# A ring of ten loaded blocks and interleaved steps in the routed layers, ones rows by DMA and paired head loads in the attention

**Profile.** The page is one execution under the profiler, slowest core; times in us unless marked ns, Lnnn a source line. Parts: engine busy times, 40 slices in busy tenths (PEclk is TensorE's granted clock), DMA queues, the critical chain, the costliest instruction groups (busy, mean ns, idle before and its releaser), DMA issues.

```text
span 2942.1 us, 46938 instructions
## 1 busy us (share of the span) xinstructions
PE 2148.7 (73%) x11683; PEld 1240.1 (42%) x11683; DVE 1930.1 (66%) x3880; ACT 1137.5 (39%) x1904; POOL 1247.7 (42%) x1378
## 2 busy tenths in 40 slices
PE   2559957489787799999995269553899996346763
PEld 1347724367544233333331269531344442336662
DVE  3844454645536688888886424367899996786662
ACT  1324533244533155555553034321344444124441
POOL 5310020300202288888885563434455554553134
PEclk9879978799888699999996589766899999566565
DMA  3554310744303511121114233224122223312232
GB/s 84 207 140 114 80 59 12 272 113 115 99 0 127 182 40 40 40 49 40 40 38 139 81 99 98 64 85 171 35 59 55 54 59 77 101 49 83 80 90 72
DMA packets 225859, 253.31 MB, mean 86 GB/s; under 512 B 33255, under 2 KB 159240, under 8 KB 225228
## 3 DMA queue, kind: packets, MB, share of 16 engines
q1 hardware_dynamic: 216492, 232.68, 27.2%
q0 software_dynamic: 9216, 18.89, 2.4%
HBM read 128.31 MB, written 122.32 MB: 85 GB/s over the span
## 4 chain that ended last, share of the span: by engine, by line
PE 39%; DVE 18%; issue 12%; SPq 9%; POOL 8%; DMA 6%; ACT 3%; DVEq 1%; POOLq 1%; ACTq 1%; PEldq 0%
PE bank L1148 6%; PE bank L1078 6%; PE bank L1142 5%; PE bank L1114 4%; SPq L937 4%; PE bank L1842 3%; DVE work L1253 2%; DMA work<-rows_scr 2%; DVE work L459 2%; POOL rows_scr L1700 2%; PE bank L1441 2%; POOL work L651 2%; PE bank L1448 2%; POOL work L1709 2%; DVE work L434 2%
## 5 line engine op out<-in xcount | busy, mean ns | idle before, releaser
L1206 ACT ACTIVATE work<-bank 128x1024 f32<-128x1024 f32 (+2 forms) x704 | 522.1, 742 | 661.3 <-PE bank L1114 343.5
L1253 DVE TENSOR_REDUCE work<-bank 128x1 f32<-128x512 f32 (+1 forms) x896 | 529.9, 626 | 80.1 <-PE bank L1078 58.8
L908 POOL TENSOR_TENSOR r_work<-work 128x1024 fp32r<-128x1024 f32 (+4 forms) x256 | 425.0, 1660 | 239.4 <-ACT work L1206 239.0
L1078 PE MATMUL bank<-work 96*128 96x512 bf16 (+1 forms) x896 | 334.8, 377 | 57.8 <-DMA work<-v_scr 46.6
L908 DVE TENSOR_TENSOR r_work<-work 128x1024 fp32r<-128x1024 f32 (+3 forms) x256 | 296.4, 1158 | 21.2 <-ACT work L1206 19.8
L1142 PE MATMUL bank<-work 128*64 128x512 bf16 (+1 forms) x896 | 276.8, 378 | 27.7 <-ACT work L1219 22.7
L1148 PE MATMUL bank<-r_work,vr_all 128*64 128x512 f32 (+1 forms) x896 | 296.9, 401 | 0.0
L1114 PE MATMUL bank<-work 99*128 99x512 bf16 (+1 forms) x896 | 269.2, 362 | 0.5 <-ACT work L1206 0.5
L1709 POOL DMA_INDIRECT work<-made_scr,work x128 | 126.5, 988 | 279.7 <-DMA made_scr<-work 193.5
L1250 DVE TENSOR_REDUCE work<-bank 96x4 f32<-96x512 f32 x192 | 131.7, 687 | 154.9 <-PE bank L1073 149.1
L651 POOL TENSOR_TENSOR work<-work 128x352 bf16<-128x352 f32 (+2 forms) x80 | 90.6, 1132 | 266.3 <-DVE work L778 266.3
(11 more groups left out here) (258 smaller groups left out, 4400.2 us busy)
## 6 DMA issues: line engine op xcount, KB each, us to landing
z_scr<-work SPq DMA_DIRECT2D x384, 64.0 KB, 1.9
work<-z_scr SPq DMA_DIRECT2D x96, 256.0 KB, 4.0
work<-k_stack SPq DMA_DIRECT2D x64, 222.0 KB
work<-q_stack SPq DMA_DIRECT2D x64, 216.0 KB
work<-rows_scr SPq DMA_DIRECT2D x108, 128.0 KB, 2.3
made_scr<-work SPq DMA_DIRECT2D x108, 128.0 KB, 1.8
work<-q_stack SPq DMA_DIRECT2D x64, 192.0 KB
work<-k_stack SPq DMA_DIRECT2D x64, 192.0 KB
```

The lines of the kernel that those rows point to most:

```text
L908: eng.tensor_tensor(R["rest"][t % 4][:, lo:T], R["p"][t % 4][:, lo:T], R["high"][t % 4][:, lo:T], ALU.subtract).then_inc(S[name], 1)
L1078: last = pe.matmul(o[:, 0:w], R["q"][0:sr, j, t * P:(t + 1) * P], R["k"][0:sr, j, k0:k0 + w], start=True, stop=True)
L1206: act.activation(o, x, ACT.Exp, scale=SCALE).then_inc(S["exp"], 1)
L1253: ins = v.tensor_reduce(R["mh"][:, j % 4, t, k0 // CH:k0 // CH + 1], o[:, 0:w], AX_X, ALU.max)
```

**Timings so far.**

| | before |
|---|---|
| median of 3 runs | 2949.19 us |
| profiled execution, its own time | 2943.78 us |
| its span | 2942.1 us |
| TensorE (PE) busy | 2148.7 us, 73% |
| VectorE (DVE) busy | 1930.1 us, 66% |
| ScalarE (ACT) busy | 1137.5 us, 39% |
| GpSimd (POOL) busy | 1247.7 us, 42% |
| mean granted clock of TensorE | 0.837 |

**Reference program.**

```python
# windowed attention (2 layers): 8 heads of 16, keys t-16..t+16, masked
scores = einsum('bthd,btwhd->bhtw', q, kg) / sqrt(D)
scores = where(mvalid, scores, -1e9)
out = einsum('bhtw,btwhd->bthd', softmax(scores), vg)
# full and causal attention: softmax(q k^T * scale) v over 1024 keys

# first routed layer, 8 experts, top 2
h = gelu(xf @ W1[e].T);  out += gates[:, e] * (h @ W2[e].T)

# second routed layer, 16 experts, top 2, and a shared expert
g = clip(h[..., ::2], -gate_clamp, gate_clamp)
u = clip(h[..., 1::2], -up_clamp, up_clamp)
te = g * sigmoid(g * alpha) * gate_scale * (u + up_shift)
y = sum over the two experts of weight * (te @ expert_w2 + expert_b2)
```

**Patch.** The ring of loaded blocks has ten places in place of six; it now lies over the gate's buffers, which are dead by then. In the second routed layer VectorE's four steps are ordered gate clip of the next block, gated product of this one, up clip of the next, last product of this one, and ScalarE copies the expert's weights ahead of the sigmoid. In the attention, one row set of ones is written to memory once and loaded into all slots by one DMA a tensor, the large fills and SyncE's wait for the fills are gone, the windowed heads are loaded in pairs, and the queue sends the first rows of maxima after the loads of four slots (three in the full and causal calls).

```diff
-        RING_IN, RING_OUT, RING_GOT = 6, 3, 4
+        RING_IN, RING_OUT, RING_GOT = 10, 3, 4
+        turn_rows = ga_all[:, 0:RING_IN * 2 * P].rearrange("p (n q d) -> p n q d", n=RING_IN, q=2)
 ... (swi_act: the copy of the weights to sw_w(i) now ahead of the sigmoid)
 (swi_dve)
-                    clip(n, e)
+                    clip_gate(n, e)
+                if 0 <= s < total:
+                    gated(s, before)
+                if 0 <= n < total:
+                    clip_up(n, e)
                 if 0 <= s < total:
                     product(s, before)
 (em_dve, em_sp_mask)
+            v.memset(em_ones.bitcast(F32), TWO_ONES).then_inc(EM["mask_rows"], 1)
+            sp.dma_start(k_ones, em_ones).then_inc(EM["mask_out"], 16)
 (attn_sp)
+            def load(i, j):
+                n = g["pair"]
+                u, s = g["slots"] * i + j, load_sem(S, g, j)
+                for name, stack, width in (("q", q_stack, g["nq"]), ("k", k_stack, g["nk"])):
+                    sp.dma_start(R[name][0:STACK, j:j + n, :],
+                                 stack[bass.ds(u * HD, n * HD), :, 0:width].rearrange(
+                                     "(n d) s t -> (d s) n t", n=n)).then_inc(s, 16)
                 if g["mode"] == "window":
+                    sp.dma_start(R["k"][STACK:STACK + 3, j:j + n, :],
+                                 spread(k_mask[bass.ds(i, 1), :, 0:g["nk"]].rearrange("b r t -> (b r) t"), n)
+                                 ).then_inc(s, 16)
+                sp.dma_start(R["vc"][:, j:j + n, :, :].rearrange("p n t d -> p n (t d)"),
+                             v_flat[bass.ds(u, n), :, 0:g["nt"] * HD].rearrange("u p x -> p u x")).then_inc(s, 16)
+            def spread(rows, n):
+                return rows.unsqueeze(1).broadcast_to([rows.shape[0], n, rows.shape[1]])
...
-            sp.wait_ge(S["init"], at(2 * (g["before"]["calls"] + l + 1)))
-            sp.wait_ge(S["init_k"], at(g["before"]["init"] + (l + 1) * g["fills"]))
-            for j in range(g["slots"]):
-                load(0, j, True)
+            for name, lo in (("q", STACK), ("k", g["score_rows"]))[0 if g["mode"] == "window" else 1:]:
+                sp.dma_start(R[name][lo:lo + 3, :, :], spread(k_ones[:, 0:R[name].shape[2]], g["slots"])
+                             ).then_inc(S["ones"], 16)
+            load(0, 0)
+            if g["pair"] == 1:
+                load(0, 1)
+            load(0, 2)
             row(0, 0)
             if not g["late"]:
                 row(0, 1)
+            for j in range(4 if g["pair"] == 2 else 3, g["slots"], g["pair"]):
+                load(0, j)
 (in the loop)
-                    sp.wait_ge(S["pv"], at(step_no(g, l, i, j + 1, 0)))
-                    load(i + 1, j)
+                    if (j + 1) % g["pair"] == 0:
+                        sp.wait_ge(S["pv"], at(step_no(g, l, i, j + 1, 0)))
+                        load(i + 1, j + 1 - g["pair"])
 (attn_pool, attn_dve: the fills of the ones rows are gone; attn_pe waits for S["ones"] at its start
  and for S["init_k"] ahead of its loop)
```

More of the change, by code:

```diff
@@ L92, in geometries @@
     out = {}
-    before = dict(calls=0, mx=0, red=0, sc=0, items=0, qk=0, chain=0, init=0, oev=0, stores=0, z=0, rest_v=0, rest_p=0, rest_n=0)
+    before = dict(calls=0, mx=0, red=0, sc=0, items=0, qk=0, chain=0, init=0, ones=0, oev=0, stores=0, z=0, rest_v=0, rest_p=0, rest_n=0)
     for mode, calls in (("window", LAYERS), ("full", 1), ("causal", 1)):
@@ L102, in geometries @@
         g["loads"] = 4 if mode == "window" else 3
+        g["pair"] = 2 if mode == "window" else 1
         g["rest"] = {"window": "nnn", "full": REST_FULL, "causal": REST_CAUSAL}[mode]
@@ L110, in geometries @@
         g["late"], g["turn"] = mode == "full", {"window": 1, "full": 0, "causal": 6}[mode]
-        g["fills"] = 3 if mode == "window" else 2
+        g["fills"] = 2 if mode == "window" else 1
+        g["ones"] = 2 if mode == "window" else 1
         before["calls"] += calls
         before["init"] += calls * g["fills"]
+        before["ones"] += calls * g["ones"]
         before["stores"] += calls * (B // 2) * g["stores"]
@@ L173, in build @@
         k_mask = scratch("k_mask", (B, 3, 1184), BF16)
+        k_ones = scratch("k_ones", (3, 1184), BF16)
         v_scr = scratch("v_scr", (B, H, P, 12 * HD))
@@ L287, in build @@
         em_mr = [take([3, 1184], BF16) for _ in range(B)]
+        em_ones = take([1184], BF16, 3)
         def em_batches(eng, body):
@@ L299, in em_sp_mask @@
         def em_sp_mask(sp):
+            sp.wait_ge(EM["mask_rows"], at(1))
+            sp.dma_start(k_ones, em_ones).then_inc(EM["mask_out"], 16)
             for b in range(B):
-                sp.wait_ge(EM["mask_rows"], at(3 * (b + 1) + 1))
+                sp.wait_ge(EM["mask_rows"], at(3 * (b + 1) + 2))
                 sp.dma_start(k_mask[b:b + 1, :, :], em_mr[b][0:1, :, :]).then_inc(EM["mask_out"], 16)
-            sp.wait_ge(EM["mask_out"], at(B, 16))
+            sp.wait_ge(EM["mask_out"], at(B + 1, 16))
         def em_pool(pool):
@@ L355, in em_dve @@
             m.then_inc(EM["mask_rows"], 1)
-            v.wait_ge(EM["mask_rows"], at(1))
+            v.wait_ge(EM["mask_rows"], at(2))
             for b in range(B):
@@ L846, in build, with load_sem @@
                     "pv", "oev", "chain"]
-        AT_DMA = ["load0", "load1", "load2", "load3", "row0", "row1", "row2", "row3", "z0", "z1"]
+        AT_DMA = ["load0", "load1", "load2", "load3", "row0", "row1", "row2", "row3", "z0", "z1", "ones"]
         def slot_sem(S, kind, j):
-            return {"load": [S["load0"], S["load1"], S["load2"], S["load3"]], "row": [S["row0"], S["row1"], S["row2"], S["row3"]],
+            return {"row": [S["row0"], S["row1"], S["row2"], S["row3"]],
                     "z": [S["z0"], S["z1"]]}[kind][j % (2 if kind == "z" else 4)]
+        def load_sem(S, g, j):
+            return [S["load0"], S["load1"], S["load2"], S["load3"]][j // g["pair"]]
         def scrambled(scr):
@@ L862, in loads_before, with loads_in @@
         def loads_before(g):
-            return sum(GEO[m]["loads"] * n * (U // 4) for m, n in (("window", LAYERS), ("full", 1), ("causal", 1))
+            return sum(GEO[m]["loads"] * n * (U // GEO[m]["slots"]) for m, n in
+                       (("window", LAYERS), ("full", 1), ("causal", 1))
                        if GEO[m]["before"]["calls"] < g["before"]["calls"])
-        def loads_in(g, l, i, j):
-            return at(loads_before(g) + g["loads"] * (l * (U // 4) + i * (g["slots"] // 4) + j // 4 + 1), 16)
+        def loads_in(g, l, i):
+            return at(loads_before(g) + g["loads"] * (l * (U // g["slots"]) + i + 1), 16)
         def rows_in(g, l, i, j):
@@ L912, in attn_sp @@
             R = AB[g["mode"]]
[L914 to L926, removed]
-                if g["mode"] == "window":
[L928 to L931, removed]
+            def load(i, j):
[5 more added lines that the diff above has]
+                                     "(n d) s t -> (d s) n t", n=n)).then_inc(s, 16)
+                if g["mode"] == "window":
+                    sp.dma_start(R["k"][STACK:STACK + 3, j:j + n, :],
[5 more added lines that the diff above has]
+                return rows.unsqueeze(1).broadcast_to([rows.shape[0], n, rows.shape[1]])
             def row(i, j):
@@ L974, in attn_sp @@
                 sp.wait_ge(slot_sem(S, "z", x), at(g["before"]["z"] + (l + 1) * (U // 2) * len(g["z_parts"]), 16))
-        def ones_rows(buf):
-            return buf[STACK:STACK + 6, :, :].rearrange("p a b -> p (a b)").bitcast(F32)
         def attn_pool(pool, S, l, g):
             R = AB[g["mode"]]
[L983 to L987, removed]
+            if g["mode"] != "window":
+                pool.memset(R["mh"], -BIG).then_inc(S["init"], 1)
             def values(i, j, fresh=False):
                 u = first(g, l) + g["slots"] * i + j
-                pool.wait_ge(slot_sem(S, "load", j), loads_in(g, l, i, j))
+                pool.wait_ge(load_sem(S, g, j), loads_in(g, l, i))
                 settled(pool)
@@ L1063, in max_step @@
                 if s == 0:
-                    pe.wait_ge(slot_sem(S, "load", j), loads_in(g, l, i, j))
+                    pe.wait_ge(load_sem(S, g, j), loads_in(g, l, i))
                 pe.wait_ge(S["red"], at(g["before"]["red"] + (l * U + g["slots"] * i + j) * NS + s + 1 - 2))
@@ L1170, in body @@
                         turn_max(i2, j2)
+            pe.wait_ge(S["ones"], at(g["before"]["ones"] + (l + 1) * g["ones"], 16))
+            settled(pe)
             for j in range(2):
@@ L1178, in attn_pe @@
                 score_step(0, 0, t)
+            pe.wait_ge(S["init_k"], at(g["before"]["init"] + (l + 1) * g["fills"]))
+            settled(pe)
             walk(pe, g, body)
@@ L1299, in body @@
                         split(i2, j2)
-            fills = [(ones_rows(R["k"]), TWO_ONES)]
             if g["mode"] == "window":
```

(23 more changed lines are left out.)

**Outcome.** The edit saved 2.3% of the run time.

The changed kernel takes 2883.17 us (median of 4 runs, 2878.45 to 2886.25) where the kernel of before takes 2950.07. The ratio is 0.9772, with a 95% interval of 0.9758 to 0.9787. It is faster by 67 us.

The account below looks back on a forecast made before the run. The prediction took the load wait to bound the second routed layer, and late loads and rows the window attention's start. Terms: 40 + 24 + 5 = 69, less 4 for collisions: 65 us, so 2884 us, range 2866 to 2908.

Parts of the forecast that it names:

- The load was a loop: Second routed layer: with six places, transposes wait 2.31 us for a load issued after a store; ten places give four tiles' slack.
- What sets a block once the load is gone: Second routed layer: VectorE's 2.29 us plus register loads and waits, or TensorE's 2.72 us, should set a tile.
- The size of a block: Second routed layer: 3.05 us a tile with the change, midway between 2.7 and 3.4, against 3.70 before.
- the term of 40 us: Second routed layer's gain: 0.65 us saved on each of 62 tiles, 40 us.
- The attention: Attention phases: first windowed score some 12 us earlier, 24 us for two layers, plus 5 us from full and causal calls.
- The full call: Full attention: loses only a shorter fill, a gain of about 2.5 us.
- The causal call: Causal attention: loses only a shorter fill, a gain of about 2.5 us.
- The first routed layer: First routed layer: bound by TensorE, so it keeps its time.
- The way to slower: Window attention: score rows queue behind longer pair loads; 32 pairs at 2.31 us lose 74 us, about 2958; slower's chance 0.03.
- The 4 us taken off for transfers that collide: Whole kernel: 4 us subtracted from the summed gain of 69 us for transfers that now collide.

**Why the total was right, and where its parts were not.**

The main cause of the 67 us is in the second routed layer, where two loops set the time of a block and the change opens both. One passes through the load of a block's rows, which with a ring of six is issued only behind the store of a made block; the other passes between ScalarE and VectorE and holds a copy of weights. Opened alone, the first brings 16.3 us and the second 18.7 us; together they bring 50.9 of the profiles' 62 us. From ScalarE's table load at its start to the end of the span, the profiles show:

| second routed layer, all with the new attention but the first row | to the end of the span |
|---|---|
| before: ring of six, former order | 341.0 us |
| ring of six, both engines in the new order | 322.3 us |
| ring of ten, former order | 324.7 us |
| ring of ten, VectorE's new order alone | 326.6 us |
| ring of ten, ScalarE's new order alone | 288.8 us |
| ring of ten, both (the changed kernel) | 290.1 us |
| ring of seven, both | 290.0 us |

**The load was a loop: right.** The prediction read that each block's transposes wait for a load that is issued only after a store, and that a longer ring takes this away. With everything else changed and the ring back at six places, the kernel took 2912.25 us, 29 more, and TensorE again waited 52.6 us for loads. With seven places it took 2876.95 us, no slower than with ten. So it is a latency, not a lack of bandwidth: a place more lets the same chain of store, load of 2.2 to 2.5 us, and transposes stretch over three blocks in place of two. The chain of waits before the change came back to its load after 7.12 us (2743.50 to 2750.62) and then after 7.44:

```profile
2750.62 2.51 DMA work<-rows_scr
2758.06 2.29 DMA work<-rows_scr
```

Over three blocks that would be an estimated 2.4 to 2.5 us a block, less than the 2.76 us that VectorE and ScalarE need. In the Trainium skill, "SBUF — State Buffer", section "The DMA setup-cost knee", a transfer costs a roughly fixed 2 us and then its bytes at 436 GB/s. For a block of 128 KB that is an estimate of 2.3 us from the page, and the trace's 2.31 us agrees.

**What sets a block once the load is gone: this step missed a loop.** The prediction named the sum of VectorE or of TensorE, and treated the order of the steps as trimmings: a short wait taken out between the two products, and a weight copy tucked under the clip. With the ring of ten and the former order, however, the kernel took 2913.12 us, so that without the order the ring would have brought less than half of the layer's gain. The loop is low part and gate clip on VectorE, sigmoid, weight copy, eviction and high part on ScalarE, and the low part again. Neither engine in it is full, so busy times do not show it (in 80 us of the former order VectorE is busy 54.53 us and ScalarE 39.60). From the sigmoid's start to the eviction's it is 1.08 us with the copy between them, and 0.50 us without (2682.64 to 2683.14 after the change). The difference, 0.58 us, is the step from 2.76 us a block to 3.35. The copy moved together with the read of its expert's number, and no run parts the two; the copy itself takes 0.52 us. With ScalarE's order alone the kernel took 2877.73 us; with VectorE's alone, 2916.22 us. The interleaving of VectorE's steps thus brought nothing that these runs can show: without it VectorE still waits 0.15 us between its two products, and its own chain takes 2.76 us, the same as the loop through ScalarE. So what the prediction named, VectorE's sum with its reads and waits, does bound a block, but only once the copy is out of the way. In the Trainium skill, "TensorE: Matmul & The Clock Gate", section "Architectural detail: the array is 16× 32×32, not 1× 128×128", ScalarE and VectorE take their instructions strictly in order. By that rule a copy that stands ahead of the eviction is in the eviction's time whatever it works on. The traces agree: with a ring of ten, blocks take 3.39 and 3.37 us in the two kernels that have the copy there, and 2.79 and 2.80 in the two that do not.

**The size of a block: predicted 3.05 us, measured 2.79.** The estimate was a midpoint between 2.7 and 3.4, and the term of 40 us was mis-sized: the layer gave 50.9. The blocks alone gave 226.1 - 170.4 = 55.7 us; 2.0 us are lost ahead of the first block (46.2 us from the table load in place of 44.2; the other runs have 44.0 to 46.4 whatever their ring), and 2.8 us behind the last (73.5 in place of 70.7), where over half of the chain of waits is GpSimd's.

**The attention: predicted 29 us, measured 12 to 14.** With its former attention the kernel took 2897.13 us, 14 more than the changed one, and the phases of the two traces sum to 12.1. The prediction expected the first score of a windowed layer 12 us earlier. It came 8.4 us earlier: the loads began 6.5 us sooner, but TensorE's first work only 1.9 us sooner. A pair carries 1082 KB where a head carried 541, and a second pair is issued right behind the first, while the DMA engines are full (busy share 1.06 from 157 to 163 us); no run parts these. Of the 8.4, the phase kept 6.4 and 6.0 us in these two profiles, and 5.8 and 5.6 us in the means of all eight (two with the former attention, six with the new). The full call was to gain 2.5 us and shows no gain: 578.1 and 579.9 us in the two kernels with the former attention, 578.8 to 580.4 in the six with the new. Its loads start 0.7 us after the table load in place of 2.9, but 2 MB of weights for the first routed layer are issued just ahead of them in both kernels (w_e, 2048 KB). From 981 to 987 us the DMA engines' busy share is 0.96 to 0.97, and TensorE's first matmul comes 11.0 us after the table load, where it was 10.1. So an earlier issue behind that transfer seems to have bought nothing; no run took the transfer away. The causal call, with no such transfer, gained 2.0 of its 2.5: 436.7 to 437.3 us in the six, 439.1 and 439.6 in the two.

**The first routed layer: right.** It keeps its time (256.9 us from its table load to the next phase's before, 257.0 after), and TensorE is busy 162 of 167 us among its blocks, before and after.

**The way to slower did not come.** A pair's longer load was to hold the score rows back by up to 2.31 us each time. Both windowed phases became shorter, and TensorE's waits for the rows there fell from 19.6 and 21.0 us to 15.6 and 13.4.

So the total, 2884 us against 2883.17, is luck in part. It rests on two errors that cancel: 11 us too little for the routed layer, and 15 to 17 too much for the attention. The 4 us taken off for transfers that collide were not measured by any run, and the profiles' parts sum to 62 us, 5 less than the medians' 67.

**What to carry to other kernels.**

Where no engine of a pipelined loop is full, list every loop that passes from engine to engine, and add its pieces up; opening the slowest one only brings the time down to the next. An instruction that nobody waits for soon, such as a copy of weights for a later block, belongs where its in-order engine would wait anyway, and not between two steps of such a loop. Give a load ring the one place more that takes its latency off the chain. Before you issue a load earlier, look at what the DMA engines are doing then.

**What was not expected of the hardware.**

TensorE's level changed with the time of a block. With blocks of 3.37 us (ring of ten, VectorE's order alone) it was busy 51.07 us of 60 and its granted clock was 0.50, the 1.2 GHz level; with ScalarE's order alone, blocks of 2.80 us, it was busy 43.95 us of 60 at 0.87, mostly the 2.4 GHz level. The faster kernel has the lower busy time and the higher clock. At the lower level TensorE's work alone is an estimated 51.07 / 60 x 3.37 = 2.87 us a block, 0.08 us more than the changed kernel takes, so over many blocks it needs the higher level for its time. Why the level rose was not tried.

The level does not explain the shorter block, though. Both levels occur in both kinds of kernel for a few blocks. With ScalarE's order alone there is a stretch at the lower level throughout (the columns are the stretch, the busy time of TensorE, its weight loads, VectorE, ScalarE and GpSimd, then the granted clock, the DMA engines' busy share and GB/s):

```profile
2704.60:2710.10 5.50, 5.50 (x25) 4.92 (x25) 4.40 (x10) 3.10 (x8) 0.00 (x0) 0.50 0.32 94
```

VectorE's gate clips start at 2704.67, 2707.43 and 2710.20 there, so two blocks take 2.76 and 2.77 us at the lower level. With the ring of ten and the former order there is a stretch at the higher level:

```profile
2820.00:2830.00 10.00, 4.40 (x32) 3.40 (x31) 7.26 (x18) 5.23 (x14) 3.78 (x4) 1.00 0.33 93
```

Its gate clips start at 2822.22 and 2825.85, 3.63 us apart, and in another such stretch (2642.90 to 2649.90, granted clock 1.00) at 2643.20, 2646.34 and 2649.68. So with the copy between sigmoid and eviction a block takes 3.14 to 3.63 us at the higher level, and without it 2.76 us at the lower one. The shorter block is the copy's doing and not the clock's. For how many blocks 2.76 us would hold at the lower level is open: TensorE is busy in all of the 5.50 us.

The windowed phases differ by some microseconds between executions of the same attention code: 210.1, 214.3, 211.6 and 206.5 us for the first of them in the changed kernel and in the runs with a ring of six, with the former order, and with a ring of seven. The 6 us between the medians with rings of seven and of ten are within that.
